# Loads in pieces and ahead of their turn, shorter borders between stages, and a second attention without a loop

## The chip, the cores and the metric

The kernel runs on one core of a Trainium2 chip. TensorE (PE in the rows) multiplies matrices, VectorE (DVE), ScalarE (ACT) and GpSimd (POOL) work on tiles, and SyncE (SP) issues most DMA transfers. Each has its own instruction list and waits for the others on semaphores. The metric is the device time of one execution in microseconds (us). The kernel before takes 2334.49 us in the median of three runs (2331.39 to 2340.75).

## The reference

For 4 batches of 256 tokens of width 512 two layers are computed, each an attention and a feed-forward part, with residuals and layer norms between them. Layer 0 attends over a context of 1601 rows per batch and has a feed-forward part with integer-quantised tokens and ternary weights. Layer 1 has 32 query heads on 4 key/value heads, over 256 + 1601 = 1857 keys, and a low-rank mixture of experts.

```python
# layer 0, attention: Q = x Wq + bq, K = ctx Wk + bk
attended = softmax(Q K^T / sqrt(512)) @ ctx
# layer 0, feed-forward: tokens rounded to integers, weights to -1, 0, 1
h = square(relu(act_quant(x) @ weight_quant(w_up).T))
y = act_quant(h) @ weight_quant(w_down).T
# layer 1, attention: 4 kv heads, 8 query heads on each
q = (latents @ Wq).reshape(b, q_len, 4, 8, 128)
k = (concat([context, latents]) @ Wk).reshape(b, kv_len, 4, 128)   # v likewise
out = softmax(q k^T / sqrt(128)) @ v
out = out.reshape(b, q_len, 32 * 128) @ Wo
# layer 1, feed-forward: base = x base_W.T, 2 of 28 experts of rank 8 added
```

## The kernel before

Every product in 32 bits is made as three 16-bit matmuls of a high and a low part (`mm3`, L60 to L62). ScalarE writes the high part, VectorE the rest.

**prepare, attention0.** `attention0` goes through 4 batches. A batch computes the keys of four kv heads for layer 1 (stored in `k_scr`), the first attention, and the values for layer 1 (13 tiles, stored in `v_scr` in four parts by `value_stores`). Beside this GpSimd splits Wq and Wo of layer 1 in 64 pieces (`wq_scr`, `wo_scr`), and VectorE works through the feed-forward weights in eight pieces of 512 KB per batch: SyncE loads one with `ffn_piece` (L571), VectorE uses it in `ffn(b, n)` (L851, or L884 and L887). In VectorE's list `ffn(b, 0)` stands ahead of the low parts of the query and of the third piece of keys of heads 0 and 1, which TensorE's queries wait for. Pieces 0 and 1 of a batch are issued at the start of that batch, behind the value stores of the last one. In the last batch the token tiles 1 to 7 of the next stage are quantised beside the value tiles (`half_token`, `token_integers`, `tokens`); tile 7 comes last, with and after the last value tile.

**ffn0.** 8 token tiles: `up(n)` (L1228), `relu` (L1271), `squares` (L1298 and what follows), `scale` (L1276), `integers` (L1310), a DMA transpose, `down(n)` (L1239), `result` (L1315), and per batch the layer norm (`batch_var`, `norm_power` on GpSimd, `batch_norm`, `turn`, `norm_hi`, `batch_low`). The rounding to integers is shared: VectorE makes 512 columns of each tile and GpSimd 1536 (1024 each in the first and last).

**attention1_ffn1.** 16 units (kv head, batch) of 8 heads; G counts the 128 heads. In `step` of head G, TensorE computes the scores of both halves of the tokens, the query of head G+1, attends head G-2 with weights that DMA transposes turned (L1471 and L1474, four per head), and projects head G-3. Steps 5 and 6 of a unit compute the latent keys and values of the next one. The steps of TensorE, VectorE and ScalarE are in a loop (`units`, `Fori`) of seven passes of 16 heads, from G = 4 on; the first four heads and the last twelve are written out. SyncE and GpSimd have no loop here. Where the kv head changes, SyncE loads Wq (L137) in one transfer of 2 MB in step 5 of the last unit of a kv head, and Wo (L1385) in another in step 1 of the first, behind a wait for the last projection. Keys (L142) and values (L1389) of the next unit, 801 and 832 KB, are loaded in steps 0 and 2 of each unit. All transfers of SyncE go through one queue with its DMA transposes. What remains after the last head (gates and experts) is not changed.

Between stages stands a border: each is a `Block`, and no engine goes on before all have come to its end.

## Time and profile before

| | |
|---|---|
| median of 3 runs | 2334.49 us |
| the profiled execution, its own time | 2333.75 us |
| its span | 2331.9 us |
| TensorE busy | 2204.9 us, 95% of the span |
| VectorE, ScalarE, GpSimd busy | 75%, 56%, 23% |

The span runs from the first instruction to the last; times in rows count from its start. The profiled execution's time is 1.85 us above its span. A row of a timeline gives the start, the duration, the engine, the line and what it writes and reads, and in brackets how long the engine had been idle and what ended this. A row of windows gives for each engine the busy time and, after them, the granted TensorE clock as a share of 2.4 GHz, the share of busy DMA engines, and GB/s. Rows of equal instructions that follow each other are merged, with their number behind an x.

### The profile page before, as it was taken

What the parts mean: (1) busy time and instruction counts of PE and PEld (TensorE: products, weight loads), DVE (VectorE), ACT (ScalarE), POOL (GpSimd) and SP (SyncE); (2) the same over time, 40 slices, a digit from 0 to 9 for tenths busy, and PEclk for the clock granted to TensorE, in tenths of its full rate; (3) what the DMA queues carried; (4) which work ended last, traced back from release to release, by engine and by line L of the source; (5) the groups of instructions that cost most, each with busy time, mean ns of one, the idle gap of its engine ahead of it and who ended that gap; (6) DMA issues with size and microseconds to landing.
All of it is one profiled execution on the core that took longest, in us unless ns stands there. A gap on an engine that the chain in (4) does not pass through costs nothing.

```text
span 2331.9 us, 40700 instructions
## 1 busy us (share of the span) xinstructions
PE 2204.9 (95%) x14826; PEld 1422.1 (61%) x14830; DVE 1756.8 (75%) x2677; ACT 1302.6 (56%) x1963; POOL 540.7 (23%) x873
## 2 busy tenths in 40 slices
PE   6998989997699999999999999999999989999999
PEld 4544444443366666676776666676666667677665
DVE  5454545467798887887888788788878878888986
ACT  3232323225276666765666676567657656766761
POOL 2888986725200000010000000000100010001000
PEclk8999999998799999999999999999999999999999
DMA  9787797735399999999999999999999999999890
GB/s 263 243 191 259 200 290 197 209 107 124 98 188 175 173 185 147 190 194 206 170 172 185 147 192 184 210 165 182 169 159 184 193 206 153 194 169 179 165 180 37
DMA packets 1164088, 421.65 MB, mean 181 GB/s; under 512 B 1115763, under 2 KB 1115763, under 8 KB 1163891
## 3 DMA queue, kind: packets, MB, share of 16 engines
q1 hardware_dynamic: 1150498, 381.21, 84.1%
q0 software_dynamic: 10240, 33.56, 4.4%
q10 hardware_dynamic: 3152, 4.20, 0.5%
q8 instruction: 130, 2.13, 0.4%
q14 instruction: 68, 0.55, 0.1%
HBM read 98.52 MB, written 45.63 MB: 62 GB/s over the span
## 4 chain that ended last, share of the span: by engine, by line
PE 64%; issue 2%; DVE 2%; SPq 2%; DMA 2%; ACT 1%; DVEq 0%; POOL 0%; ACTq 0%
PE ps L60 21%; PE ps L61 21%; PE ps L62 21%; DMA weightsT<-weights 2%; SPq L1471 2%; DVE row_max L1676 1%; ACT weights L1570 1%; PE ps L1932 1%; PE ps L1931 1%; ACT weights L1576 0%; SPq L1474 0%; DVE row_max L1678 0%; PE ps L1955 0%; DVE weightsT L1845 0%; PE ps L2023 0%
## 5 line engine op out<-in xcount | busy, mean ns | idle before, releaser
L1570 ACT ACTIVATE weights<-ps,row_max 128x1024 f32<-128x1024 f32 (+1 forms) x512 | 525.0, 1030 | 402.8 <-DVE row_max L1678 402.7
L1676 DVE TENSOR_REDUCE row_max<-ps 128x1 f32<-128x1024 f32 (+1 forms) x512 | 552.1, 1120 | 196.2 <-PE ps L62 188.4
L1657 DVE SCALAR_TENSOR_TENSOR weights<-weights,row_sum 128x1857 f16<-128x1857 f32 x256 | 550.9, 2152 | 29.1 <-ACT weights L1576 28.7
L1576 ACT ACTIVATE weights<-weights,row_sum 128x1857 f16<-128x1857 f32 x256 | 473.0, 1848 | 137.3 <-DMA weightsT<-weights 93.7
L60 PE MATMUL ps<-weightsT,values 128*128 128x256 f16 x1792 | 488.4, 273 | 1.0 <-issue 1.0
L62 PE MATMUL ps<-weightsT,values 128*128 128x256 f16 x1792 | 488.5, 273 | 0.0
L61 PE MATMUL ps<-weightsT,values 128*128 128x256 f16 x1792 | 488.5, 273 | 0.0
L60 PE MATMUL ps<-big,qT 128*128 128x512 f16 (+2 forms) x1152 | 413.1, 361 | 36.5 <-ACT weights L1570 25.5
L1541 POOL COPY weights<-weights 128x63 f16<-128x63 f16 x256 | 60.3, 236 | 1524.4 <-ACT weights L1576 1524.4
L61 PE MATMUL ps<-big,qT 128*128 128x512 f16 (+2 forms) x1152 | 412.3, 360 | 0.0
L62 PE MATMUL ps<-big,qT 128*128 128x512 f16 (+2 forms) x1152 | 411.4, 360 | 0.0
L60 PEld LDWEIGHTS ps<-big,qT 128*128 128x128 f16 x1152 | 112.7, 98 | 162.8 <-ACT weights L1570 24.8
L60 PEld LDWEIGHTS ps<-weightsT,values 128*128 128x128 f16 x1792 | 175.1, 98 | 26.0 <-issue 1.8
L61 PEld LDWEIGHTS ps<-weightsT,values 128*128 128x128 f16 x1792 | 175.3, 98 | 23.9
L62 PEld LDWEIGHTS ps<-weightsT,values 128*128 128x128 f16 x1792 | 175.3, 98 | 20.3
L61 PEld LDWEIGHTS ps<-big,qT 128*128 128x128 f16 x1152 | 113.6, 99 | 118.8 <-issue 4.6
L62 PEld LDWEIGHTS ps<-big,qT 128*128 128x128 f16 x1152 | 112.9, 98 | 115.7 <-issue 4.3
L61 PE MATMUL ps<-xT,big 128*128 (+1 forms) x512 | 140.2, 274 | 1.6 <-issue 1.6
L60 PE MATMUL ps<-xT,big 128*128 (+1 forms) x512 | 140.5, 274 | 0.0
L62 PE MATMUL ps<-xT,big 128*128 (+1 forms) x512 | 140.0, 273 | 0.0
L695 POOL TENSOR_SCALAR wp_spl<-wp_raw 128x512 f16<-128x512 f32 x64 | 99.7, 1558 | 16.3 <-DMA wq_scr<-wp_spl 5.4
L814 DVE SCALAR_TENSOR_TENSOR k_stage<-ps,k_stage 128x512 f16<-128x512 f32 (+1 forms) x64 | 35.9, 573 | 88.3 <-ACT k_stage L736 88.3
(273 smaller groups left out, 3482.2 us busy)
## 6 DMA issues: line engine op xcount, KB each, us to landing
values<-v_scr SPq DMA_DIRECT2D x16, 832.0 KB, 5.6
k_scr<-k_stage SPq DMA_DIRECT2D x16, 801.0 KB, 7.6
big<-k_scr SPq DMA_DIRECT2D x16, 801.0 KB, 5.9
ctx_raw<-in_ctx_dram SPq DMA_DIRECT2D x12, 1024.0 KB, 13.5
v_scr<-xT SPq DMA_DIRECT2D x12, 1024.0 KB, 5.2
wp_raw<-in_L_xattn_Wq_dram POOLq DMA_DIRECT2D x32, 256.0 KB, 4.7
fp_raw<-in_L_ffn_w_up_dram SPq DMA_DIRECT2D x16, 512.0 KB, 5.9
wq_scr<-wp_spl POOLq DMA_DIRECT2D x32, 256.0 KB, 4.6
```

The source lines that it names most:

```text
L60: nc.tensor.matmul(out, a[0], b[0], start=start, stop=False)
L61: nc.tensor.matmul(out, a[0], b[1], start=False, stop=False)
L62: return nc.tensor.matmul(out, a[1], b[0], start=False, stop=stop)
L695: nc.gpsimd.tensor_scalar(wspl[:, s, 0, :], wraw[:, s, :], SW, None, ALU.mult).then_inc(w_hi, 1)
L814: nc.vector.scalar_tensor_tensor(dst, src, scale, hi, ALU.mult, ALU.subtract).then_inc(done, 1)
L1471: sp.dma_start_transpose(pT[:, h % 2, 0:KT1, q * 128:(q + 1) * 128], hl[:, q, 0, :]).then_inc(t_done[q], 16)
L1541: nc.gpsimd.tensor_copy(hl[:, q, 0, NK:NKA], hl[:, q, 0, NK - LAST:NK - LAST + DUP]).then_inc(hi_packed, 1)
L1570: nc.scalar.activation(sc[:, q, o:o + w], scores_half(f), ACT.Exp, bias=mx[:, q, 2:3], scale=1.0 / (SQ * SX), accum_out=rs[:, q, f:f + 1]) ...
L1576: nc.scalar.activation(hl[:, q, 0, 0:NK], sc[:, q, :], ACT.Copy, scale=rs[:, q, 3:4]).then_inc(h_done, 1)
L1657: nc.vector.scalar_tensor_tensor(dst, src, scale, hi, ALU.mult, ALU.subtract).then_inc(done, 1)
L1676: last = nc.vector.reduce_max(mx[:, q, f:f + 1], scores_half(f), AX.X)
L1931: nc.tensor.matmul(turned, vb[:, e, kt, HD:2 * HD], pT[:, h % 2, kt, :], start=False, stop=False)
```

## The change

1. `attention0`, SyncE: pieces 0 and 1 of batch b + 1 are issued at the end of batch b, ahead of its value stores.
2. The border of `attention0` and `ffn0`: the last two parts of the values, token tile 7 on VectorE and GpSimd, and its transpose stand at the head of `ffn0`.
3. `ffn0`: VectorE makes all integers, in two halves of 1024 columns, and GpSimd none. The normalisation of a batch and its turning come earlier. Wq comes in eight pieces of 256 KB, four ahead of the keys and four between the transposes.
4. The border of `ffn0` and `attention1_ffn1`: the moments of the last tile and the last power stand in the second stage. The tiles of the last batch are turned in steps 4 and 5, one each, not both in step 2; the values of unit 1 are loaded in step 6.
5. The latent keys and values of unit 1 are computed in heads 0 and 1 (before, in 5 and 6), and the first query ahead of the latents of unit 0.
6. `attention1_ffn1`: Wq and Wo come in 8 pieces of 256 KB each per kv head, one or two after a head's pair of transposes, from step 4 of the last unit to step 3 of the next. The wait for the last projection goes.
7. The loop `units` is replaced by `heads`: all 128 heads are written out.

```diff
-def load_wq(sp, K, wq_scr, kv):
-    sp.dma_start(K["wq"].rearrange("p i c s n -> p (i c) (s n)"),
-                 wq_scr[bass.ds(kv, 1)].rearrange("a i p n -> p (a i) n")).then_inc(K["wq_loaded"], 16)
+def load_wq(sp, K, wq_scr, kv, c, i):
+    sp.dma_start(K["wq"][:, i, c].rearrange("p s n -> p (s n)"), wq_scr[kv, 2 * i + c]).then_inc(K["wq_loaded"][c], 16)
...
             def batch(b):
...
-                ffn_piece(b, 0)
-                ffn_piece(b, 1)
+                if b == 0:
+                    ffn_piece(0, 0)
+                    ffn_piece(0, 1)
...
                     tokens(5, 6)
-                    value_stores(b, 2)
-                    value_stores(b, 3)
-                    tokens(7)
                     return
+                ffn_piece(b + 1, 0)
+                ffn_piece(b + 1, 1)
                 for j in range(len(CUT_TILES)):
...
         @block.gpsimd
         def _(pool):
             nc.gpsimd.memset(magic[:, :], MAGIC).then_inc(const, 1)
-            for n in range(NT):
-                pool.wait_ge(scaled, n + 1)
-                if n >= 2:
-                    for k in range(2):
-                        pool.wait_ge(h_turned[n % 2][k], 16 * (n // 2))
-                nc.gpsimd.tensor_scalar(hb[:, n % 2, part(n):F], hr[n % R][:, part(n):F], MAGIC, 127.0, ALU.subtract,
-                                        ALU.min).then_inc(hb_pool, 1)
-                if n >= 5:
-                    norm_power(nc, pool, K, n - 5)
-            norm_power(nc, pool, K, NB - 1)
+            token_integers(nc, pool, M, NT - 1)
+            for b in range(NB - 1):
+                norm_power(nc, pool, K, b)
 
         @block.sync
         def _(sp):
-            load_wq(sp, K, wq_scr, 0)
+            for k in (2, 3):
+                store_values(sp, K, M, v_scr, NB - 1, k)
+            sp.wait_ge(M["xq_ready"], NT)
+            turn_token(sp, M, NT - 1)
+            for i in range(DC):
+                load_wq(sp, K, wq_scr, 0, 0, i)
             load_keys(sp, K, k_scr, 0, 0)
...
             for n in range(NT):
                 down(n)
+                if n >= 2 and n % 2 == 0:
+                    turn(n - 2)
+                    turn(n - 1)
                 if n + LEAD < NT:
                     up(n + LEAD)
-                if n >= 3 and n % 2:
-                    turn(n - 3)
-                    turn(n - 2)
...
             for n in range(1, NT):
+                if n == NT - 1:
+                    for k, done in zip(V_STORES, K["v_stored"]):
+                        act.wait_ge(done, k * (NB + 1))
+                    for m in range(QT):
+                        norm_hi(nc, act, K, m, ps[:, 4 + m % 2, :])
                 relu(n)
                 scale(n - 1)
...
+            last_token = Chain(dve, x_chain)
+            token_scales(nc, K, M, NT - 1, last_token)
+            token_scaled(nc, M, NT - 1, last_token)
             squares(0)
...
             for n in range(NT):
+                if n >= 3 and n % 2:
+                    batch_low(n // 2 - 1)
                 result(n)
-                if n % 2:
+                if n % 2 and n < NT - 1:
                     batch_var(n // 2)
-                if n >= 4 and n % 2 == 0:
-                    batch_low(n // 2 - 2)
-                if n >= 2 and n % 2 == 0:
-                    batch_norm(n // 2 - 1)
                 if n + LEAD < NT:
                     squares(n + LEAD)
                 if n + LEAD - 1 < NT:
                     integers(n + LEAD - 1)
-            batch_low(NB - 2)
+                if n % 2 and n < NT - 1:
+                    batch_norm(n // 2)
...
-        def units(first, rest, eng):
-
-
-            first()
-            with eng.Fori(0, NU // 2 - 1) as i:
-                for e in range(2):
-                    rest(i * 2 + e, e, True)
-            rest(NU - 2, 0, True, 0)
-            rest(NU - 1, 1, False, GRP)
+        def heads():
+
+            for u in range(NU):
+                for h in range(GRP):
+                    yield u, u % 2, h, u * GRP + h, u < NU - 1
...
+            def weights(u, kv, b, h, q):
+
+
+                if b == NB - 1 and kv + 1 < KVH:
+                    if h in (4, 5):
+                        if (h, q) == (4, 0):
+                            sp.wait_ge(q_ready, u * GRP + GRP // 2)
+                        load_wq(sp, K, wq_scr, kv + 1, 0, (h - 4) * 2 + q)
+                    if h == 7:
+                        if q == 0:
+                            sp.wait_ge(q_ready, (u + 1) * GRP)
+                        load_wq(sp, K, wq_scr, kv + 1, 1, q)
+                    if h in (4, 5, 6, 7) and q == 1:
+                        load_wo(sp, kv + 1, h - 4)
+                if b == 0 and kv:
+                    if h == 0:
+                        load_wq(sp, K, wq_scr, kv, 1, 2 + q)
+                    if h in (0, 1, 2, 3) and q == 1:
+                        load_wo(sp, kv, h + 4)
...
                         turn(u, h, q)
-                        if (h, q) == (1, 1) and b == 0 and kv:
-                            sp.wait_ge(wo_ready, u * QT)
-                            load_wo(sp, kv)
+                        weights(u, kv, b, h, q)
...
-                        if (h, q) == (2, 0):
+                        if (h, q) == ((2, 0) if u else (6, 0)):
...
-                        if (h, q) == (5, 0) and b == NB - 1:
-                            sp.wait_ge(q_ready, (u + 1) * GRP)
-                            load_wq(sp, K, wq_scr, kv + 1)
...
             def first():
+                query(0, 0)
                 latent_keys(0, ps[:, WB, 0:NTOK])
                 latent_values(0, ps[:, WB + 1, 0:NTOK])
-                query(0, 0)
...
+            first()
+            for u, e, h, G, more in heads():
+                step(u, e, h, min(G, LEAD), more)
```

Three places of the instruction lists follow. The first is SyncE's list at the end of the first batch, before; `fp_raw` is the buffer of the feed-forward pieces, `v_scr` gets the values, `ctx_raw` the context.

```order
L659 DMA v_scr<-xT 128x4x1024
L278 DMA ctx_raw<-in_ctx_dram 65x512
L293 DMA_TRANSPOSE big<-big 128x16x128 x2
L659 DMA v_scr<-xT 128x4x1024
L293 DMA_TRANSPOSE big<-big 128x16x128 x4
L293 DMA_TRANSPOSE big<-big 128x4x128 x2
L659 DMA v_scr<-xT 128x4x1024
L649 DMA v_scr<-xT 65x4x128 x2
L650 DMA v_scr<-xT 63x4x128
L651 DMA v_scr<-xT 63x4x128
L571 DMA fp_raw<-in_L_ffn_w_down_dram 128x1024 x2
L274 DMA ctx_raw<-in_ctx_dram 128x4x512 x3
```

The same place now:

```order
L589 DMA fp_raw<-in_L_ffn_w_down_dram 128x1024 x2
L143 DMA v_scr<-xT 128x4x1024
L297 DMA ctx_raw<-in_ctx_dram 65x512
L312 DMA_TRANSPOSE big<-big 128x16x128 x2
L143 DMA v_scr<-xT 128x4x1024
L312 DMA_TRANSPOSE big<-big 128x16x128 x4
L312 DMA_TRANSPOSE big<-big 128x4x128 x2
L143 DMA v_scr<-xT 128x4x1024
L149 DMA v_scr<-xT 65x4x128 x2
```

The two loads of `fp_raw` have moved from behind all value stores and context transposes to ahead of them. The second place is SyncE's list in the first unit of the second kv head, before; `wo_scr` holds the Wo of the group, `weightsT` the turned weights of a head.

```order
L142 DMA big<-k_scr 128x2x1602
L1471 DMA_TRANSPOSE weightsT<-weights 128x15x128
L1474 DMA_TRANSPOSE weightsT<-weights 128x15x128
L1471 DMA_TRANSPOSE weightsT<-weights 128x15x128
L1474 DMA_TRANSPOSE weightsT<-weights 128x15x128
L1471 DMA_TRANSPOSE weightsT<-weights 128x15x128
L1474 DMA_TRANSPOSE weightsT<-weights 128x15x128
L1385 DMA big<-wo_scr 128x8x1024
L1471 DMA_TRANSPOSE weightsT<-weights 128x15x128
```

Now, from the same load of keys on:

```order
L156 DMA big<-wq_scr 128x1024
L160 DMA big<-k_scr 128x2x1602
L1468 DMA_TRANSPOSE weightsT<-weights 128x15x128
L1471 DMA_TRANSPOSE weightsT<-weights 128x15x128
L156 DMA big<-wq_scr 128x1024
L1387 DMA big<-wo_scr 128x1024
L1468 DMA_TRANSPOSE weightsT<-weights 128x15x128
L1471 DMA_TRANSPOSE weightsT<-weights 128x15x128
L1468 DMA_TRANSPOSE weightsT<-weights 128x15x128
L1471 DMA_TRANSPOSE weightsT<-weights 128x15x128
L1387 DMA big<-wo_scr 128x1024
```

The one transfer of 128x8x1024 ahead of a head's transposes has become transfers of 128x1024, at most two at one place beside the keys. The third place is VectorE's list in `ffn0` around the result of the second tile; before:

```order
L1310 TENSOR_SCALAR h_int<-big 128x512
L1315 SCALAR_TENSOR_TENSOR x_all<-ps,shf,x_all 128x512
L79 BN_STATS row_moments<-x_all 128x6
L91 BN_AGGR mvc<-row_moments 128x2 x2
L93 TENSOR_SCALAR vec<-mvc 128x2
L1297 MEMSET shf 128x1
```

The same place now, with what follows it:

```order
L1307 TENSOR_SCALAR h_int<-big 128x1024 x2
L1312 SCALAR_TENSOR_TENSOR x_all<-ps,shf,x_all 128x512
L80 BN_STATS row_moments<-x_all 128x6
L92 BN_AGGR mvc<-row_moments 128x2 x2
L94 TENSOR_SCALAR vec<-mvc 128x2
...
L1307 TENSOR_SCALAR h_int<-h_relu 128x1024 x2
L103 TENSOR_TENSOR yhc<-yhc 128x2
L104 TENSOR_TENSOR yhc<-yhc,vec 128x2
L105 TENSOR_SCALAR yhc<-yhc 128x2
L106 TENSOR_TENSOR yhc<-yhc 128x2
L121 TENSOR_SCALAR prob<-x_all,mvc,yhc 128x512 x2
```

VectorE makes both halves of the integers, and the normalisation of a batch stands right behind the squares and integers that follow its variance.

## Rows read from the trace of the kernel before

**Rows 1.** The page: busy time, share and instructions of each engine.
```profile
PE 2204.9 (95%) x14826; PEld 1422.1 (61%) x14830; DVE 1756.8 (75%) x2677; ACT 1302.6 (56%) x1963; POOL 540.7 (23%) x873
```
**Rows 2.** Windows, one per unit of eight heads, of 14 units.
```profile
734.06:833.72 99.66, 99.66 (x726) 69.67 (x725) 84.31 (x117) 68.47 (x98) 7.63 (x32) 1.00 0.98 176
833.72:937.91 104.19, 101.31 (x726) 69.91 (x725) 84.35 (x117) 68.53 (x98) 7.62 (x33) 0.98 0.98 169
937.91:1038.12 100.21, 99.99 (x726) 69.54 (x725) 84.27 (x117) 68.48 (x98) 9.49 (x33) 1.00 1.03 194
1038.12:1145.62 107.50, 102.50 (x726) 70.50 (x725) 84.25 (x117) 68.47 (x98) 7.63 (x32) 0.97 1.03 184
...
2073.33:2173.48 100.15, 100.15 (x731) 70.27 (x730) 88.56 (x132) 68.56 (x98) 8.59 (x33) 1.00 0.98 175
sum 1439.42, PE 1409.87 PEld 978.26 DVE 1184.27 ACT 959.17 POOL 109.62; mean PE 100.70 PEld 69.88 DVE 84.59 ACT 68.51 POOL 7.83
```
**Rows 3.** Waits in 1280 to 1300 us: engine, line, what was waited for, total, times, longest.
```profile
PE ps L60 <- issue: 3.5, 1, 3.5
```
**Rows 4.** Waits in 1060 to 1100 us.
```profile
ACT weights L1576 <- DMA weightsT<-weights: 12.1, 4, 7.9
PE ps L60 <- ACT weights L1570: 5.0, 1, 5.0
```
**Rows 5.** Timeline of VectorE and TensorE at the starts of batches 1 and 3.
```profile
183.01 0.69 DVE L851 TENSOR_SCALAR fp_raw<-fp_raw 128x1024 f32<-128x1024 f32 x1 [11.40 <-DMA fp_raw<-in_L_ffn_w_down_dram]
423.67 1.53 DVE L884 TENSOR_SCALAR fp_tern<-fp_raw,tot 128x1024 bf16<-128x1024 f32 x1 [6.52 <-DMA fp_raw<-in_L_ffn_w_down_dram]
...
187.33 0.39 PE L60 MATMUL ps<-xT,m_split 128*128 128x256 f16 x1 [7.44 <-DVE k_stage L814]
...
191.15 0.28 PE L60 MATMUL ps<-xT,m_split 128*128 128x256 f16 x1
...
428.28 0.40 PE L60 MATMUL ps<-xT,m_split 128*128 128x256 f16 x1 [4.41 <-DVE k_stage L814]
```
**Rows 6.** Timeline of SyncE's queue and TensorE at the first border.
```profile
520.66 6.20 SPq L313 DMA_TRANSPOSE ctx_raw<-xq  x2
...
531.40 1.20 SPq L313 DMA_TRANSPOSE ctx_raw<-xq  x1
...
533.30 10.02 PE L1228 MATMUL ps<-up_T,xqT 128*128 128x512 bf16 x32 [9.27 <-PEq L467]
```
**Rows 7.** Timeline of VectorE and GpSimd in ffn0.
```profile
544.08 2.29 DVE L1298 CUSTOM_DVE_ANT_0 h_relu<-h_relu 128x2048 f32<-128x2048 f32 x1 [0.40 <-issue]
...
547.05 0.76 DVE L1310 TENSOR_SCALAR h_int<-h_relu 128x1024 bf16<-128x1024 f32 x1
...
551.34 4.83 DVE L1310 TENSOR_SCALAR h_int<-h_relu 128x512 bf16<-128x512 f32 x1
...
587.41 0.75 DVE L1315 SCALAR_TENSOR_TENSOR x_all<-ps,shf,x_all 128x512 f32<-128x512 f32 x1
...
604.15 1.29 DVE L132 SCALAR_TENSOR_TENSOR xT<-ps,xT 128x512 f16<-128x512 f32 x2
...
606.27 1.00 DVE L120 TENSOR_SCALAR prob<-x_all,mvc,yhc 128x512 f32<-128x512 f32 x2
...
617.76 1.28 DVE L132 SCALAR_TENSOR_TENSOR xT<-ps,xT 128x512 f16<-128x512 f32 x2
...
550.40 10.99 POOL L1197 TENSOR_SCALAR h_int<-h_relu 128x1536 bf16<-128x1536 f32 x2 [0.54 <-ACT h_relu L1276]
```
**Rows 8.** Timeline of ScalarE and TensorE in ffn0 and at the second border.
```profile
554.45 2.47 ACT L1271 ACTIVATE big<-ps,unit 128x512 f32<-128x512 f32 x4
...
595.49 1.97 PE L1248 MATMUL ps<-id,prob 128*128 128x128 f32 x8 [10.84 <-DVE prob L120]
...
620.42 0.37 PE L60 MATMUL ps<-xT,wk_split 128*128 128x256 f16 x1 [3.72 <-issue]
```
**Rows 9.** DMA in 2126 to 2240 us: packets, MB and share of the instruction queues.
```profile
q8 instruction: 7, 0.11, 0.4%
q14 instruction: 6, 0.05, 0.1%
```

More of the change, by code:

```diff
@@ L2074, in first @@
             def first():
+                query(0, 0)
                 latent_keys(0, ps[:, WB, 0:NTOK])
                 latent_values(0, ps[:, WB + 1, 0:NTOK])
-                query(0, 0)
-                for h in range(LEAD):
-                    step(0, 0, h, h, True, h - LEAD)
-            def rest(u, e, more, k=None):
-                for h in range(LEAD, GRP):
-                    step(u, e, h, LEAD, more, None if k is None else k + h - LEAD)
-                for h in range(LEAD if more else 0):
-                    step(u + 1, 1 - e, h, LEAD, True, None if k is None else k + GRP - LEAD + h)
-            units(first, rest, pe)
+            first()
+            for u, e, h, G, more in heads():
+                step(u, e, h, min(G, LEAD), more)
             G = NU * GRP
```

237 lines of the change are left out of this document (119 added, 118 removed).

## The prediction

> **What bounds the kernel.** I read the page first: TensorE is busy 95% of the span, so what counts is when it is idle or slow [rows 1]. Windows of 20 us over the whole span showed where: batch starts, the border at 524 to 533 us, ffn0 (560 to 620 us), the first heads, and places about 100 us apart in the second attention. I then cut that attention into its units. A clean unit takes 99.66 us and TensorE is busy for all of it; others with the same 726 matmuls take 104.19, 100.21 and 107.50 [rows 2]. The waits inside these say why, and timelines gave the rest. The other engines have slack in a clean unit: VectorE 84 of 100 us, ScalarE 68 [rows 2].
>
> **Second attention: loop and loads (parts 6, 7).** The 14 units from the second on take 1439.42 us; at 99.66 each they would take 1395.24, so 44.2 lie above it [rows 2]. Each kind of long unit comes three times, and the last of the 14, which is already written out, takes 100.15, its 0.5 being layer-norm work that stays. 43.7 us are left.
> - The unit of 104.19 holds a return of the loop and no group weight. In another such unit TensorE waits 3.5 us for "issue", that is for no other engine [rows 3], and its clock is 0.98 against 1.00 [rows 2]. Without a return this has no cause left.
> - The unit of 107.50 holds a return and the 2 MB of Wo. The weights wait 12.1 us in four waits for DMA transposes queued behind it, and TensorE waits 5.0 for ScalarE [rows 4]. The return lies in the same head, so the two can't be told apart here.
> - The unit of 100.21 holds the 2 MB of Wq, at another head: 0.55 above clean.
>
> In the changed list no transfer of 2 MB stands before a transpose. A clean unit already passes 801 KB of keys and 832 KB of values at no cost. The largest load at one place is now keys and one 256 KB piece, 1.06 MB, three times. By the Wq unit, 0.55 us for 2 MB, this costs up to 0.5 each time, so 1.7 are left in all. The query's first piece wait is satisfied four steps earlier; the removed wait on the last projection held up SyncE's queue, and the order of attend and project in TensorE's list covers it. Gain: 42; bounds 30 (the Wo stall halves only) and 44.
>
> The unit already written out has no wait for issue, and instruction packets arrive there as they do elsewhere [rows 2, 9]. The Trainium skill, "Runtime: NRT & Kernel Launch", section "Instruction fetch mechanics", says that a taken branch outside the two loaded blocks forces a fetch and that straight code is prefetched; by that rule the trace agrees with the three returns.
>
> **Batch starts (part 1).** In batch 1 VectorE waits 11.40 us for its first feed-forward piece, and TensorE, which needs the keys behind it drained, 7.44; in batch 3 it is 6.52 and 4.41 [rows 5]. Then TensorE runs slow: 18 matmuls of 256 columns take 3.82 us from 187.33 to 191.15, at 0.21 each where the high clock has 0.11, so 1.8 are lost each time. Ahead of the value stores the pieces have some 40 us to land. I count 7.4 + 4.4 + 2 x 1.8 = 15.4. Batch 2 does its first piece late and gains nothing. VectorE's use of a piece (0.69 and about 1.2 us) stays before the keys, so some tenths may remain; bounds 8 and 16.
>
> A page speaks against cutting loads up: the Trainium skill, "DMA: Bandwidth & Descriptors", section "Measured (HBM→SBUF, 128 partitions, SWDGE, issued from GpSimd)", wants 1 MiB or more per DMA for 75% of peak. By it the 256 KB pieces would take longer in sum; no row here has a 256 KB load alone on this queue, and what decides is how long one of them holds a transpose.
>
> **First border (part 2).** SyncE's list is what ends attention0: its last transpose runs at 531.40 to 532.6, and TensorE starts at 533.30, 0.7 behind [rows 6]. The changed stage ends with the transposes that end at 526.86. So 527.6 for TensorE: gain 5.7. What moved into ffn0 (four small value stores, one transpose, 2.5 us of VectorE, 1.9 of GpSimd) lies beside the first up matmuls and relus, since VectorE's first squares come 7.3 us into the stage. Bounds 3 and 6.
>
> **ffn0 (part 3).** From 533.30 to VectorE's end at 617.76 + 1.28 = 619.04 it takes 85.7 us [rows 6, 7]. GpSimd spends 5.5 us on its 1536 columns, and VectorE's 512 columns beside it take 4.83, while 1024 took 0.76 [rows 7]. The Trainium skill, "SBUF — State Buffer", section "SBUF: two separate sides", says VectorE and GpSimd share a port pair that one holds for a whole instruction; by that rule the trace agrees. All integers on VectorE are 2 x 0.76 = 1.5 us per tile. The new stage, from its start at 0:
> - The ramp is ScalarE's as before: relu of tile 4 ends at 556.92, that is 23.6 [rows 8]. Squares take 3.0 per tile (544.08 to 547.05) [rows 7], with integers(2) before squares(4) these end at 27.6.
> - VectorE's list then holds 5 integers (7.5), 3 squares (9), 8 results (6.0), 7 moments (4.9, 0.7 each), and for three batches variance, inverse, two normalisations and two low parts (0.4 + 0.8 + 1.00 + 1.29 = 3.5 each, 10.5) [rows 7]: 38 us, to 65.5.
> - It is not always fed. up(7) now stands behind the turns of batch 0, which wait for VectorE's normalisation; so relu(7), squares(7) and scale(6) come late: 3.2 us idle. The last three results wait for matmuls and powers, about 4.5. TensorE waits twice some 4.5 us for a normalisation and starts again slow (its 8 transposes took 1.97 after such a wait [rows 8]): 2 more.
>
> That gives 75 us, a gain of 11. Bounds: 0, if the two-sided waiting of VectorE and TensorE grows to what the shared rounding cost; 20, if VectorE never waits.
>
> **Second border and first heads (parts 4, 5).** TensorE starts 1.4 after VectorE's end [rows 7, 8]; that stays. The first query runs under the latents instead of behind them (0.9). Latent keys and values of unit 1, 12 matmuls of 256 and 24 of 128 columns, at 0.11 and half of it 2.6 us, leave heads bound by TensorE for heads 0 and 1, in which it has no attention work and waits; 8 transposes, up to 1.97 [rows 8] and about 1.1 fast, go the other way. VectorE and ScalarE bear 0.4 more in two heads that they bound. Sum 2; bounds -1 and 4.
>
> **Sum.** 42 + 15.4 + 5.7 + 11 + 2 = 76.1. The profiled execution took 2333.75, 0.7 below the median of the runs: 2257.6, or 2258 as a median. I say 2257.
>
> **Rivals.**
> - A: the loads stay in the way. Pieces of 256 KB stand between transposes in eight heads of a border in place of one. For it: the DMA engines are busy at 0.98 to 1.04 in all units [rows 2]. Against it: 832 KB pass free. Parts 6 and 7 then give 30, the sum 64: 2270.
> - B: ffn0 gains nothing, since the norms of a batch hold TensorE's up(7) and VectorE carries 12 us more. For it: the 10.84 us that TensorE now waits for a normalisation [rows 8]. Against it: that wait was the work of contended instructions. 2269.
> - C: the batch starts keep most of their wait, because the next thing late is the context's transposes or stores. Gain 4 in place of 15: 2269.
> - D, slower: written-out code is fetched late. In the 114 us of the written-out end 7 packets came on the larger instruction queue [rows 9]; 13 units more are 1296 us, so 80 packets. If each stopped TensorE for the 3.5 us of a return [rows 3], 280 us would come on top: 2537. It turns slower than before from 1.0 us per packet on (76 / 80). Against it: TensorE was busy for all of 100.15 us there [rows 2].
> - E: the edits don't do what they say, as the waits of the long units have another cause and stay: 2257 + 42 = 2299.
>
> **How the numbers follow.** Forecast 0.68; A 0.08, B 0.10, C 0.06, D 0.03, E 0.05. The forecast's own terms scatter by about 10 us. The range 2240 to 2282 takes in A, B and C and two of them together, and below the upper bound of ffn0 with some of the others; D and E lie outside, with some of the scatter. Half a per cent, 12 us, is about what can be told from no change here. Faster 0.95, same 0.01, slower 0.04.
>
> **What would show it.** Units of 99.7 throughout, with no wait for issue and transposes under 1 us late, show parts 6 and 7 right; a unit of 103 or more where the kv head changes speaks for A, waits for issue at irregular places for D. VectorE's first `fp_raw` of batches 1 and 3 should have no wait for DMA. TensorE's first up matmul should come 5 to 6 us sooner against its last value matmul, all `h_int` rows should take 0.7 to 0.8 us, and ffn0 73 to 77 us; 82 or more speaks for B.

## The result, and the profile after

The changed kernel takes 2259.65 us in the median (2257.19 to 2262.27, 5 runs), against 2335.60 (2331.39 to 2340.75, 5 runs) of the kernel before beside it: 0.9675, interval 0.9657 to 0.9692. The profiled execution took 2262.27, with a span of 2260.2; that of before took 2333.75. So the traces below explain a difference of 71.5, while the medians lie 76 apart: the profiled execution of the changed kernel is the longest of its five, 2.6 above their median, and that of before lies 1.9 below its own.

TensorE is busy for 97% of the span where it was 95% [rows 1]. Its busy time fell by 19 us for the same matmuls, since fewer of them ran at the slow clock (the mean granted clock is 0.990, before 0.978):

```profile
PE 2186.0 (97%) x14830; PEld 1416.9 (63%) x14830; DVE 1737.8 (77%) x2685; ACT 1303.7 (58%) x1963; POOL 498.7 (22%) x865
```

**Units.** Windows of the changed kernel, one per unit of eight heads (times, length, then busy us and instructions of TensorE, weight loads, VectorE, ScalarE, GpSimd, then granted clock, DMA share, GB/s). They answer to [rows 2]:

```profile
798.19:897.08 98.89, 98.89 (x720) 69.22 (x719) 83.28 (x116) 68.48 (x98) 7.63 (x33) 1.00 0.97 177
...
996.73:1099.02 102.29, 100.64 (x734) 70.47 (x733) 84.89 (x118) 68.48 (x98) 9.50 (x33) 1.00 1.02 194
...
1396.98:1502.14 105.16, 102.29 (x733) 70.69 (x731) 84.91 (x118) 68.37 (x98) 9.49 (x32) 0.98 1.02 188
...
1800.21:1901.84 101.63, 99.72 (x726) 69.69 (x724) 84.02 (x117) 68.40 (x98) 11.36 (x32) 1.00 1.04 195
...
sum 1403.88, PE 1397.45 PEld 976.77 DVE 1179.73 ACT 959.42 POOL 107.87; mean PE 99.82 PEld 69.77 DVE 84.27 ACT 68.53 POOL 7.70
```

Eleven of the 14 units take 98.7 to 100.4. TensorE's waits for issue in the 14 units are down to two, of 0.5 us or less, from eight of up to 4.0. The three units at a change of the kv head (102.29, 105.16, 101.63) are long. The windows are cut at a GpSimd instruction whose place among the heads shifts by up to 1 us, so a short unit beside a long one is partly the cut; the sum isn't touched by that. It fell from 1439.42 to 1403.88, by 35.5, and 8.6 remain above 14 clean units (0.6 of them the last unit's layer norm). ScalarE's waits at the head of the long units show where the rest lies, against 12.1 in four, 7.9 the longest, of [rows 4]. At the other two changes the longest is 4.6 and 4.8. In each of the three units TensorE then waits once for ScalarE's weights, for 1.6 to 2.9 us. The first change:

```profile
ACT weights L1590 <- DMA weightsT<-weights: 6.4, 3, 4.5
```

SyncE's queue there, with its transposes of the weights and the pieces between them:

```profile
1013.12 0.58 SPq L156 DMA_DIRECT2D big<-wq_scr  x1
1013.75 0.42 SPq L1387 DMA_DIRECT2D big<-wo_scr  x1
1014.27 2.54 SPq L1468 DMA_TRANSPOSE weightsT<-weights  x1
1016.91 1.71 SPq L1471 DMA_TRANSPOSE weightsT<-weights  x1
1018.71 3.52 SPq L1468 DMA_TRANSPOSE weightsT<-weights  x1
1022.32 2.85 SPq L1471 DMA_TRANSPOSE weightsT<-weights  x1
1025.22 0.57 SPq L1387 DMA_DIRECT2D big<-wo_scr  x1
```

The queue runs there without a gap. At the same four heads of the clean unit before it, the eight transposes take 18.7 us of queue time against 22.9 here, nothing but the keys stands between them, and the queue has gaps, here one of 2.9 us (the second column is how long a row takes, so the first row ends at 920.99):

```profile
919.38 1.61 SPq L1471 DMA_TRANSPOSE weightsT<-weights  x1
923.89 1.55 SPq L1468 DMA_TRANSPOSE weightsT<-weights  x1
```

**Batch starts.** VectorE, timeline at the starts of batches 1 and 3, against waits of 11.40 and 6.52 for the pieces [rows 5]: each piece is there when VectorE comes to it.

```profile
185.17 0.71 DVE L854 TENSOR_SCALAR fp_raw<-fp_raw 128x1024 f32<-128x1024 f32 x1 [0.16 <-DVE k_stage L817]
...
420.81 1.74 DVE L887 TENSOR_SCALAR fp_tern<-fp_raw,tot 128x1024 bf16<-128x1024 f32 x1 [0.23 <-DVE k_stage L817]
```

TensorE's longest wait there is 1.4 us. The last value matmul of attention0 starts at 509.37 instead of 523.65: 14.3 earlier. Batch 2 keeps a stall (TensorE waited 7.6 us there before, 6.2 now), which the prediction did not price. TensorE's timeline, and the waits in 300 to 325 us:

```profile
319.12 0.61 PE L61 MATMUL ps<-big,wk_split 128*128 128x512 f16 x1 [6.21 <-DVE k_stage L817]
```

```profile
ACT k_stage L739 <- DMA k_scr<-k_stage: 17.8, 1, 17.8
DVE k_stage L817 <- ACT k_stage L739: 14.7, 4, 10.2
```

ScalarE waits for the store of the keys out of the buffer it has to fill. That store stands behind two transposes on SyncE's queue:

```profile
302.74 1.44 SPq L598 DMA_TRANSPOSE up_T<-fp_tern  x1
304.23 0.73 SPq L589 DMA_DIRECT2D fp_raw<-in_L_ffn_w_up_dram  x1
305.01 4.03 SPq L598 DMA_TRANSPOSE up_T<-fp_tern  x1
309.08 0.58 SPq L589 DMA_DIRECT2D fp_raw<-in_L_ffn_w_up_dram  x1
309.71 0.94 SPq L609 DMA_DIRECT2D k_scr<-k_stage  x2
```

**First border, ffn0, second border.** TensorE's timeline, against starts at 533.30 and 620.42 and waits of 9.27, 10.84 and 3.72 [rows 6, 8]:

```profile
513.28 8.75 PE L1224 MATMUL ps<-up_T,xqT 128*128 128x512 bf16 x32 [3.53 <-PEq L486]
...
553.50 1.24 PE L1243 MATMUL ps<-id,prob 128*128 128x128 f32 x8 [2.87 <-DVE prob L121]
...
570.72 1.38 PE L1243 MATMUL ps<-id,prob 128*128 128x128 f32 x8 [4.06 <-DVE prob L121]
...
587.97 0.27 PE L61 MATMUL ps<-xT,big 128*128 128x256 f16 x1 [2.16 <-issue]
```

VectorE in ffn0, against 4.83 us for 512 columns in [rows 7]:

```profile
544.32 1.28 DVE L1307 TENSOR_SCALAR h_int<-big 128x1024 bf16<-128x1024 f32 x2
...
560.61 0.06 DVE L1294 MEMSET shf<- 128x1 f32 x1 [5.32 <-ACT h_relu L1265]
...
577.00 0.75 DVE L1312 SCALAR_TENSOR_TENSOR x_all<-ps,shf,x_all 128x512 f32<-128x512 f32 x1 [3.18 <-PE ps L1234]
```

All `h_int` rows are now pairs of 1.28 to 1.30 us, some 0.64 for each half. VectorE's busy time in the stage fell from 72.3 to 56.8 us although it makes all the integers: what it lost was time spent beside GpSimd in instructions like the one of 4.83 us. From TensorE's first up matmul to VectorE's end the stage takes 73.3 us (513.28 to 586.59) instead of 85.7. From there to the start of the 14 units it is 3.8 less than before, 111.3 against 115.0.

Instruction packets in the 14 units became fewer, not more (channel, packets, MB, share); the kernel before had 98 and 45 there:

```profile
q8 instruction: 80, 1.31, 0.4%
q14 instruction: 39, 0.32, 0.1%
```

### The profile page after: what moved, and what is told of

Read it like the earlier page. It is cut to its first block, busy times and chain, and to the rows that moved or that the text cites. A ratio compares the mean times of both kernels' runs of the same rounds, so it can differ in the third digit from the quotient of the medians.

```text
span 2260.2 us, 38195 instructions
## 1 busy us (share of the span) xinstructions
PE 2186.0 (97%) x14830; PEld 1416.9 (63%) x14830; DVE 1737.8 (77%) x2685; ACT 1303.7 (58%) x1963; POOL 498.7 (22%) x865
## 4 chain that ended last, share of the span: by engine, by line
PE 68%; DMA 2%; DVE 2%; ACT 2%; issue 1%; SPq 1%; POOL 0%; ACTq 0%; DVEq 0%
PE ps L61 22%; PE ps L63 22%; PE ps L62 22%; DMA weightsT<-weights 2%; DVE row_max L1686 1%; ACT weights L1584 1%; PE ps L1939 1%; PE ps L1940 1%; ACT weights L1590 1%; SPq L1468 0%; PE ps L1963 0%; DVE row_max L1688 0%; SPq L1471 0%; DVE weightsT L1853 0%; PE ps L2034 0%
## 5 line engine op out<-in xcount | busy, mean ns | idle before, releaser
L1590 ACT ACTIVATE weights<-weights,row_sum 128x1857 f16<-128x1857 f32 x256 | 473.0, 1848 | 99.9 <-DMA weightsT<-weights 64.4
L62 PEld LDWEIGHTS ps<-big,qT 128*128 128x128 f16 x1152 | 112.9, 98 | 117.4 <-issue 1.4
L61 PE MATMUL ps<-xT,big 128*128 128x256 f16 x512 | 140.1, 274 | 2.2 <-issue 2.2
L63 PE MATMUL ps<-xT,big 128*128 128x256 f16 x512 | 140.1, 274 | 0.0
L62 PE MATMUL ps<-xT,big 128*128 128x256 f16 x512 | 140.1, 274 | 0.0
L698 POOL TENSOR_SCALAR wp_spl<-wp_raw 128x512 f16<-128x512 f32 x64 | 100.6, 1572 | 17.2 <-DMA wq_scr<-wp_spl 5.0
```

Of the source, the lines that this page charges most:

```text
L61: nc.tensor.matmul(out, a[0], b[0], start=start, stop=False)
L62: nc.tensor.matmul(out, a[0], b[1], start=False, stop=False)
L63: return nc.tensor.matmul(out, a[1], b[0], start=False, stop=stop)
L698: nc.gpsimd.tensor_scalar(wspl[:, s, 0, :], wraw[:, s, :], SW, None, ALU.mult).then_inc(w_hi, 1)
L1590: nc.scalar.activation(hl[:, q, 0, 0:NK], sc[:, q, :], ACT.Copy, scale=rs[:, q, 3:4]).then_inc(h_done, 1)
```

## Experiments

My theory was the prediction's: five separate stalls, each gone by its own part. The open points were how the 44 us of the second attention divide between loop and loads, why 8 stay, and what ffn0 really gained. "Stage" below is from TensorE's first up matmul to its first matmul after ffn0: 87.1 us before, 74.7 changed.

**e1_no_loop**: the kernel before with the loop written out.

```diff
-            with eng.Fori(0, NU // 2 - 1) as i:
+            for i in range(NU // 2 - 1):
```

> The kernel before with only the loop of the second attention written out; group weights still in transfers of 2 MB. Theory (each return of the loop costs TensorE a stall of its own): the three units with a return and no load (104.19, 105.14, 106.66 us) become clean ones of 99.7, 17 us in all; the three with a return and Wo (107.5, 108.0, 107.5) lose nothing if the return lay in the shadow of the late transposes, or up to 17 if the two added up: 2302 to 2319 us, likeliest 2314. Rival (the long units come from transfers and transposes alone): all long units stay, 2334 to 2336. Rival (written-out code is fetched late): waits for issue at irregular places and more than 2340.

Measured: 2314.43 (2311.57 to 2321.38) against 2335.02, 0.991, interval 0.9881 to 0.9939. Units in windows:

```profile
1241.51:1341.07 99.56, 99.56 (x726) 69.77 (x724) 83.91 (x117) 68.59 (x98) 7.63 (x33) 1.00 0.97 177
...
1441.78:1548.03 106.25, 102.22 (x726) 70.41 (x724) 84.11 (x117) 68.36 (x98) 9.49 (x32) 0.97 0.96 185
...
sum 1416.67, PE 1403.26 PEld 977.79 DVE 1179.89 ACT 959.17 POOL 119.24; mean PE 100.23 PEld 69.84 DVE 84.28 ACT 68.51 POOL 8.52
```

The units with a return and no load are clean (98.93, 99.56 and 99.55, where they took 104.19, 105.14 and 106.66), and no wait for issue is left in the 14 units, so those stalls were the return. The units with Wo still take 105.48, 106.25 and 107.06, against 107.50, 108.04 and 107.48: there the return cost 0.4 to 2.0, being hidden behind the late transposes. Together -22.8, of which the first three make up 18.0.

**e2_pieces**: the kernel before with Wq and Wo in pieces and without the wait for the last projection, the loop kept.

```diff
-                        if (h, q) == (1, 1) and b == 0 and kv:
-                            sp.wait_ge(wo_ready, u * QT)
-                            load_wo(sp, kv)
+                        weights(u, kv, b, h, q)
```

> The kernel before with only Wq and Wo in pieces of 256 KB; the loop stays. Theory: the units with Wq (100.2 to 100.9) become clean, 2.6 us; those with Wo keep the return, which alone costs 4.5 to 7 and was hidden behind the transposes, and keep the 2 to 5 us that the changed kernel still shows there: 2325 to 2333 us, so most of the Wo stall can be had only with both edits. Rival (the two stalls add up, and the pieces take the whole Wo share): these units drop to 104 to 106, 2318 to 2325.

Measured: 2330.49 (2325.61 to 2341.14), 0.9979, interval 0.9961 to 0.9996: 4.5 us, and -8.5 in the units of the profile. TensorE's waits for issue in 700 to 1100 us, and three units, the first and the last with a return and no load, the middle one with a return and Wo:

```profile
PE ps L60 <- issue: 5.7, 2, 3.0
PE ps L61 <- issue: 5.1, 2, 3.1
```

```profile
838.77:946.08 107.31, 101.55 (x726) 70.44 (x725) 84.40 (x117) 68.55 (x98) 7.62 (x32) 0.98 0.95 164
...
1045.74:1153.34 107.60, 101.75 (x726) 70.38 (x725) 84.31 (x117) 68.44 (x98) 9.49 (x33) 0.98 1.04 185
...
1253.00:1355.71 102.71, 100.04 (x726) 69.44 (x725) 84.19 (x117) 68.60 (x98) 5.76 (x33) 1.00 0.98 171
```

The units with the return and Wo take 107.60, 107.52 and 105.35, so the first two are as long as they were, though the big load is gone. In the one of 107.60, TensorE waits 5.0 us for issue, where it had no such wait before: the return comes out of the shadow of the load. The three units with a return alone take 107.31, 102.71 and 102.62, so a return by itself costs 3.0 to 7.7 us here. The units with Wq are clean, at 99.66.

**e11_loop_pieces**: both on the kernel before.

> The kernel before with both edits of the second attention (loop written out and the group weights in pieces), nothing else. Alone they moved the 14 units from 1439.4 by -22.8 and -8.5, that is -31.3, while in the changed kernel they moved by -35.5. Theory: the two hide each other (a loop return falls into the stall for late transposes and is free there), so together they give 35 to 37: unit sum 1402 to 1405, time 2298 to 2300. Rival: they add, and the other 4 us come from the borders or the phase in which the units start: unit sum 1408 or more, time 2303 or more.

Measured: 2300.61 (2296.37 to 2305.09) against 2334.53, 0.9861, interval 0.984 to 0.9881.

```profile
1436.77:1538.27 101.50, 100.08 (x729) 69.99 (x727) 84.43 (x117) 68.44 (x98) 13.25 (x33) 1.00 1.04 196
...
sum 1399.93, PE 1395.85 PEld 976.21 DVE 1179.81 ACT 960.44 POOL 115.84; mean PE 99.70 PEld 69.73 DVE 84.27 ACT 68.60 POOL 8.27
```

The two together give 33.9 us where alone they give 20.6 and 4.5; in the units 39.5 against 22.8 and 8.5. The medians alone leave it open whether the two add, since their intervals are as wide as the difference of 8.8. In the units 39.5 stands against 31.3, where four profiles with the old list of the second attention (before, e3, e4, e10) sum to between 1437.9 and 1441.9. And the units with Wo show it head by head: 105.5 to 107.1 without the loop, 105.4 to 107.6 with pieces, 101.0 to 101.5 with both. So they don't add: each alone leaves the other's stall standing in the same unit. The rest above clean is 4.1 here and 8.1 in the changed kernel.

**e3_early_loads**: the kernel before with each batch's first two feed-forward pieces loaded a batch's value stores earlier.

```diff
-                ffn_piece(b, 0)
-                ffn_piece(b, 1)
+                if b == 0:
+                    ffn_piece(0, 0)
+                    ffn_piece(0, 1)
...
+                ffn_piece(b + 1, 0)
+                ffn_piece(b + 1, 1)
                 for j in range(len(CUT_TILES)):
```

> The kernel before with only the first two feed-forward pieces of each batch issued ahead of the value stores. Theory: VectorE no longer waits for DMA in batches 1 and 3 and TensorE neither for it; 14 us, 2321 us, and the last value matmul of attention0 starts 14.3 us sooner, as in the changed kernel. Rival (some of that gain came from elsewhere or is given back): under 10 us, 2326 or more.

Measured: 2321.37 (2313.85 to 2327.37), 0.9941, interval 0.9923 to 0.9958: 13.6 us in the medians, 10 to 18 by the interval. TensorE's first up matmul comes at 518.80, 14.5 earlier, with the border as before:

```profile
518.80 6.41 PE L1231 MATMUL ps<-up_T,xqT 128*128 128x512 bf16 x17 [9.21 <-PEq L467]
```

**e10_border**: the kernel before with the last two value stores and all of token 7 moved into ffn0.

```diff
-                    value_stores(b, 2)
-                    value_stores(b, 3)
-                    tokens(7)
...
+            for k in (2, 3):
+                store_values(sp, K, M, v_scr, NB - 1, k)
+            sp.wait_ge(M["xq_ready"], NT)
+            turn_token(sp, M, NT - 1)
```

> The kernel before with the first border alone changed: the last two value stores, token 7's integers and its turn are done inside ffn0, nothing else. Theory of the prediction: the border between the last value matmul of attention0 and the first up matmul shortens by 5.7 us (from 9.65 us of that stretch in the kernel before: 523.65 to 533.30; it becomes about 3.9) and the time falls by as much, about 2328. Rival: the stores and the turn of token 7 now stand ahead of ffn0's transposes on SyncE's queue and VectorE starts ffn0 with token 7's scales, so that ffn0 gives 3 us or more of it back: 2331 to 2334, with ffn0's stage (first up matmul to the first matmul of the next stage) longer than 87.1.

Measured: 2329.28 (2326.71 to 2331.73, 10 runs) against 2334.53, 0.9981, interval 0.9971 to 0.9991: 5.2 us.

```profile
530.06 8.75 PE L1230 MATMUL ps<-up_T,xqT 128*128 128x512 bf16 x32 [3.53 <-PEq L485]
```

TensorE's wait at the border falls from 9.27 to 3.53, by 5.7, and the stage doesn't lengthen (85.9). In this profile the start itself is only 3.2 earlier, since attention0 ran 2.5 longer; the median of the ten runs shows the gain, within an interval of 2 to 7. The rival, that ffn0 gives it back, is out.

**e4_integers**: the kernel before with all rounding on VectorE, in two halves, the order of the lists kept.

```diff
-                nc.vector.tensor_scalar(hb[:, n % 2, 0:part(n)], hr[n % R][:, 0:part(n)], MAGIC, ...
+                for k in range(2):
+                    nc.vector.tensor_scalar(hb[:, n % 2, k * HALF:(k + 1) * HALF], ...
```

> The kernel before with only the rounding to integers in ffn0 moved from GpSimd to VectorE, in two halves; the order of norms, turns and matmuls is the old one. Theory (contention between VectorE and GpSimd was the cost): no VectorE instruction of 4.8 or 6.1 us is left, integers take 1.3 to 1.5 us per tile, and ffn0 falls from 85.7 to 74 to 78 us: about 2325 us. Rival (the new order of norms is what gains, VectorE merely takes over 1536 more columns): ffn0 stays at 83 to 86 us, 2333.

Measured: 2317.98 (2312.79 to 2321.50), 0.9914, interval 0.988 to 0.9949: 17.0 us, more than the 10 expected. The stage takes 69.5 (534.62 to 604.15), 17.6 less than before (15.5 to 17.6 less than in the six profiles with the shared rounding) and 5.2 less than in the changed kernel:

```profile
604.15 0.37 PE L60 MATMUL ps<-xT,wk_split 128*128 128x256 f16 x1 [3.73 <-issue]
```

**e6_up_first**: the changed kernel with `up(n + LEAD)` ahead of the turns, and ScalarE's norms 0 and 1 behind relu(7).

```diff
+                if n + LEAD < NT:
+                    up(n + LEAD)
                 if n >= 2 and n % 2 == 0:
                     turn(n - 2)
                     turn(n - 1)
-                if n + LEAD < NT:
-                    up(n + LEAD)
```

> The changed kernel with up(7) ahead of the turns of batch 0 in TensorE's list of ffn0, and the first two norm_hi behind relu(7) and scale(6) in ScalarE's. Theory (the new order of norms holds up(7) and with it relu, squares and integers of the last tile, which gives back about 5 of the 17.6 us that moving the integers alone brought): ffn0, from TensorE's first up to its first matmul of the next stage, falls from 74.7 to 69 to 71 us; about 2256. Rival (what was moved into the stage, tile 7 and the value stores, costs those 5 us): stays at 74 to 75.

Measured: 2256.38 (2253.30 to 2257.53), 0.9670 of before, interval 0.9645 to 0.9695. The stage takes 69.3 (517.40 to 586.74). The wait of 2.87 for the first turn is gone and that at the second is the largest left:

```profile
569.52 1.97 PE L1243 MATMUL ps<-id,prob 128*128 128x128 f32 x8 [3.54 <-DVE prob L121]
```

So what the new order cost in ffn0, 5.2 to 5.4 us against the changed kernel's profile, was the last tile held up: up(7) behind the turns, relu(7) behind the norms; these two were not run apart. The stage took 72.9 to 74.7 in the four profiles with the changed kernel's order, so the cost is 3.5 to 5.4. The tile and the stores that moved into the stage cost nothing that shows, since e4, without them, takes 69.5. In the medians the gain is 3.3, and the intervals overlap.

**e5_wo_late**: the changed kernel with Wo pieces 4 to 7 in steps 3 to 6 of a group's first unit, not 0 to 3. **e9_spread**: besides, Wq's last two pieces one step later.

```diff
-                    if h in (0, 1, 2, 3) and q == 1:
-                        load_wo(sp, kv, h + 4)
+                    if h in (3, 4, 5, 6) and q == 1:
+                        load_wo(sp, kv, h + 1)
```

> The changed kernel with the last four pieces of Wo loaded in steps 3 to 6 of the first unit of a kv head, not in steps 0 to 3. Theory (what is left at a change of kv head comes from the bytes queued before the transposes of steps 0 to 2: keys, two pieces of Wq and one to two of Wo): 8.1 us above clean fall to 3 to 5, and the time by as much, 2255 us; the two Wq pieces beside the keys are the rest. Rival (the rest has nothing to do with Wo's pieces): no change, 2260.

> As the last, and the two Wq pieces of step 0 of the first unit moved to step 1, so that the keys are alone in step 0 as in every clean unit. Theory: all 14 units within 0.6 us of 99.66, about 8 us less than the changed kernel, 2252. Rival: the pieces before, in steps 4 to 7 of the last unit, are what makes the queue late; then 3 us or more stay above clean.

Measured: 2257.92 (2255.25 to 2260.97) and 2259.35 (2254.70 to 2261.79), ratios 0.9683 (0.9657 to 0.9710) and 0.9681 (0.9654 to 0.9708): not to be told from the changed kernel's 0.9675. The profiles show more. e5's units, and ScalarE's waits at the first change:

```profile
1396.04:1496.06 100.02, 99.72 (x726) 69.69 (x724) 83.91 (x117) 68.59 (x98) 5.76 (x33) 1.00 1.04 199
...
sum 1396.44, PE 1395.68 PEld 976.34 DVE 1179.85 ACT 960.01 POOL 100.34; mean PE 99.69 PEld 69.74 DVE 84.27 ACT 68.57 POOL 7.17
```

```profile
ACT weights L1590 <- DMA weightsT<-weights: 3.2, 4, 1.5
```

The units sum to 1396.4 and 1397.3, 0.6 and 1.5 above clean instead of 8.1. But the changed kernel's own order of the pieces gave 6.5 and 4.5 in e6 and e7, and the Wo move inside e8 below left 3.7. The sums overlap, then; the single changes of the kv head tell more. For each, the length of the unit, ScalarE's longest wait for a transpose in its first 42 us, and TensorE's longest wait for ScalarE's weights in it:

| order of the pieces | changes | unit | ScalarE | TensorE |
|---|---|---|---|---|
| the changed kernel's (its profile, e6, e7, e11) | 12 | 101.0 to 105.2 | 2.9 to 4.8 | 1.0 to 2.9 |
| Wo late (e5, e9, first change of e8) | 7 | 99.9 to 100.6 | 1.1 to 2.3 | no such wait |
| Wo late (the other two of e8) | 2 | 101.5, 101.8 | 3.9, 3.7 | 1.0, 1.6 |

The old order stalls TensorE at all 12 changes, the late one at two of nine (besides, TensorE waits 0.2 to 0.4 us for a Wo piece there), so the Wo pieces of steps 0 to 2 are most of the rest; what brings the stall back twice in e8 with the same list is open. That Wq's last two pieces matter as well is not shown: e9 has 100.3, 100.6 and 100.0 where e5 has 99.9, 100.0 and 100.0. e9's three units came out 0.4 to 0.9 above clean, close to what was expected, and its time did not. In its profile attention0, whose list had not changed, took 4.2 us longer than in the changed kernel's.

**e7_keys_stored**: the changed kernel with batch 2's first two key stores ahead of its two ternary transposes.

```diff
+                if b == 2:
+                    key_store(b, 0)
+                    key_store(b, 1)
                 ffn_weights(b, 0)
                 ffn_weights(b, 1)
```

> The changed kernel with the first two key stores of batch 2 issued ahead of that batch's first two ternary transposes in SyncE's list. Theory (in batch 2 ScalarE waits 17.8 us for the key store, which stands 9.6 us behind the staging of the keys only because of its place in the list; TensorE waits 6.2 for it and then runs slow): TensorE's wait goes, 7 to 8 us, 2252. Rival (the store is late by the DMA load of the context, not by its place): under 3 us.

Measured: 2250.23 (2246.33 to 2256.07), 0.9654 of before, interval 0.9626 to 0.9683. SyncE's queue now, and TensorE's waits in 300 to 325 us:

```profile
301.28 1.33 SPq L609 DMA_DIRECT2D k_scr<-k_stage  x2
304.81 6.67 SPq L598 DMA_TRANSPOSE up_T<-fp_tern  x1
```

```profile
PE ps L61 <- DVE cc L953: 0.5, 1, 0.5
```

The wait of 6.21 is gone and the first up matmul comes at 506.37, 6.9 earlier. In the four other profiles with the changed kernel's list up to there (its own, e5, e9, e6) it comes at 513.00 to 517.46, in e7 and e8 at 506.37 and 507.27, so the gain is 5.7 to 11.1 between single executions. The medians lie 9.4 apart and none of the four runs is as long as the shortest of the changed kernel, but the ratios, taken against runs of before beside each, differ by 0.0021, some 5 us, and their intervals overlap. The rival, under 3 us, is out by the profiles.

**e8_all**: e5, e6 and e7 together.

> The changed kernel with three moves together: output-weight pieces 4 to 7 issued in steps 3 to 6 of a group's first unit instead of 0 to 3; up(7) of ffn0 ahead of the first transposes, with norms 0 and 1 behind relu(7); keys of context batch 2 stored ahead of its first two ternary transposes. From the profiles of the three alone: units 1403.9 to 1396.4 (-7.4), ffn0's stage 74.7 to 69.3 (-5.4), first up matmul 513.3 to 506.4 (-6.9). If these are separate waits the sum is -19.7 from 2259.65, so about 2240, with unit sum within 1 us of 1396.5. If the first two share something (or the slower TensorE clock behind a stall moves elsewhere), it is 2244 to 2250, as for the keys alone (2250.23).

Measured: 2245.54 (2239.43 to 2246.11, 5 runs) against 2334.53, 0.9615, interval 0.9599 to 0.9631. It beats both kernels: the intervals of its ratio and the changed kernel's (0.9657 to 0.9692) don't touch. TensorE's first matmul after ffn0, and a unit:

```profile
576.62 0.37 PE L61 MATMUL ps<-xT,big 128*128 128x256 f16 x1 [2.16 <-issue]
```

```profile
1383.88:1485.37 101.49, 100.10 (x728) 69.78 (x726) 84.23 (x117) 68.38 (x98) 11.36 (x32) 1.00 1.05 196
```

The first up matmul (507.27) and the stage (69.35) came as expected, the units didn't: 1399.5 instead of 1396.5, two of the three changes at 101.5 and 101.8. Of the 19.7 expected, 14.1 came. The sum had two faults: it took e5's profile for typical, which is 3.0 of the missing 5.6, and it took gains read from the changed kernel's profile, the longest of its five executions, off their median, which is the other 2.6.

## Why the prediction was right, and where it wasn't

The time was predicted as 2257 and is 2259.65. The mechanisms were right, but that the time is as near as 2.7 us is in part luck. The gains were read as 76.1 us from profiles and came to 71.7 in the profiles; the medians happen to lie 76.0 apart. The terms, in the profiled executions (71.7 us of span):

| term | predicted | measured | alone on the kernel before (medians) |
|---|---|---|---|
| second attention | 42 | 35.5 | 33.9 (e11) |
| batch starts | 15.4 | 14.3 | 13.6 (e3) |
| first border | 5.7 | 5.7 | 5.2 (e10) |
| ffn0 | 11 | 12.4 | 17.0 (e4, without the new order) |
| second border, first heads | 2 | 3.8 | not run alone |

Each measured term is the difference of two executions, and most are less sharp than their decimals. The other profiles have stretches with the same lists, and show by how much these differ:

| stretch | list of before | list of the changed kernel |
|---|---|---|
| to the last value matmul of attention0 | 523.65 to 530.18 (5) | 509.10 to 513.54 (5) |
| from there to the first up matmul | 9.59 to 9.65 (6) | 3.90 to 3.92 (7) |
| ffn0 | 85.1 to 87.1 (6) | 72.9 to 74.7 (4) |
| from its end to the start of the 14 units | 112.9 to 115.1 (7) | 106.6 to 111.0 (6) |
| the 14 units | 1437.9 to 1441.9 (4) | 1399.9 to 1403.9 (4) |

In brackets is the number of profiles whose lists are, in what the stretch is about, those of before or those of the changed kernel (e11 stands for the latter in the last row). In no row do the two columns overlap, so each term is a gain. How large it is depends on the pair: 10 to 21 us in the first row, 5.7 in the second, 10 to 14, 2 to 8.5 and 34 to 42 in the others. Only the border is exact.

- **Second attention: mechanism right, size 6.5 too large.** The term that was mis-sized is "this costs up to 0.5 each time", 1.7 left in all; 8.1 were left, and 4.1 to 8.1 in the four profiles with these lists. I had scaled it from the unit with one Wq load at a head where nothing else was late. In the changed kernel the pieces stand between transposes in eight heads in a row, beside keys and values, and they fill a queue whose transposes left it only small gaps, so that one transpose after another comes late. That they come late is measured, and the table under e9 shows that moving four of the pieces takes most of it away; that the cause is the lack of gaps is my reading of the queue's rows. This is rival A in kind, at half its price: A would have left some 14. By the prediction's own signs the result is mixed: no unit was to stand above 99.7 by more than the noise and no transpose more than 1 us late, and a unit of 103 or more was to speak for A. The unit of 105.16 does, and ScalarE waits up to 4.8 for a transpose.
- **Loop against loads.** I said that the two can't be told apart in the Wo unit. e1 and e2 tell why: there is one hole in TensorE's time and two causes for it. My lower bound, 30, let the Wo stall halve; had the pieces done nothing, it would have been 22.8, as e1 shows.
- **Batch starts.** 14.3 of 15.4 in this pair of profiles, 13.6 in the medians of e3. Batch 2 "gains nothing" from this part, as said; its stall had another cause (e7), worth 6.9 between the two profiles.
- **First border.** Exact, and with its reason: the list of SyncE ended the stage, and ffn0's start had room for what moved in.
- **ffn0.** The sum was near by luck: two effects of opposite sign were each larger than I made them. The shared rounding cost 15.5 to 17.6, where my 11 with the 3.2 of idle VectorE makes 14; up(7) behind the turns, with relu(7) behind the norms, gave 3.5 to 5.4 back. How much of the first is VectorE held up beside GpSimd, and how much the wait for GpSimd's own 5.5 us, no run separates. VectorE was idle for 5.32 where I had 3.2, TensorE waited 2.87 and 4.06 where I had twice 4.5. Rival B named the mechanism and overpriced it.
- **Second border, first heads.** 3.8 in this pair, where 2 was predicted with bounds of -1 and 4; no run changes this part alone, and the table gives 2 to 8.5 for the stretch, so it is a gain, and its size is open.
- **Rival D** is out: the written-out units have no wait for issue above 0.5 us and 80 packets of instructions on the larger queue where the loop had 98, so a straight list didn't even load more. E is out by e1, C by e3.

By the rule of the Trainium skill on taken branches ("Runtime: NRT & Kernel Launch", section "Instruction fetch mechanics") a taken branch whose target is not loaded holds an engine until the target has been fetched, while straight code is fetched ahead. e1 agrees: with the branch gone, the three units with nothing but a return went from 104.2, 105.1 and 106.7 us to 98.9 to 99.6, and TensorE's waits for issue from eight to none. A return that falls into another stall cost 0.4 to 2.0 us here.

## What to carry to other kernels

Where two causes lie in the same stall, taking one away is worth little: price them as a pair (in the units 31 us apart and 39.5 together), and don't drop the second edit because the first alone gave 4.5. Before moving bulk loads off a queue that also carries short transposes on the critical path, write down every transfer between two of those transposes; here several small ones in neighbouring heads cost 1.4 to 5.5 us per change of the kv head, where one large one without the loop cost 5.8 to 7.4. When an engine's order is changed together with its work, try the work alone: here the new order cost a fifth to a third of the gain unseen. And before a term read from one pair of profiles is called measured, look at the same stretch in other executions: attention0 with one and the same list ended at times up to 6.5 us apart.

## What was not expected of the hardware

- Two executions with the same instructions and the same waits can differ by 3 us in a stretch by the clock alone. From the first matmul after ffn0 to the start of the 14 units the changed kernel took 110.0 us at a clock of 0.97, e6 and e7 took 106.6 at 1.00, each with a wait of 2.2 for issue and three of 6.2 in all, the longest 2.8, for ScalarE's weights. TensorE's busy time makes up the difference, 103.6 against 100.3. Changed kernel and e7:

```profile
587.90:697.90 110.00, 103.63 (x733) 70.79 (x734) 89.90 (x131) 74.33 (x107) 6.76 (x36) 0.97 0.95 183
```

```profile
579.20:685.80 106.60, 100.27 (x733) 69.36 (x734) 89.80 (x131) 74.35 (x107) 8.60 (x36) 1.00 0.96 188
```

- Attention0 scatters more. In five profiles with the list of before its last value matmul starts between 523.65 and 530.18, and in five with the changed list between 509.10 and 513.54. In the changed kernel and its variants the clock goes with it: 0.98 before the two early starts (509.1 and 509.4, TensorE busy 468) and 0.97 before the two late ones of 513.5 (busy 471 and 473). e3 starts it at 509.2 with 0.97 and busy 472, so the clock is not all of it.
- A loop return on its own made a unit 3.0 to 7.7 us longer (104.2 to 106.7 before, 102.6 to 107.3 in e2), and beside late transposes by 0.4 to 2.0 (107.5 to 108.0 before, 105.5 to 107.1 in e1).
- In ffn0, 512 columns on VectorE took 4.83 us beside 1536 on GpSimd, which took 5.5, while VectorE alone took 0.64 for 1024. So with the rounding of 8 tiles shared (half and half in the first and last), the stage took 15.5 to 17.6 us longer than with all of it on VectorE: giving work away cost more than it saved.
